# One-hots of codes made chunk by chunk, each in one piece, with the field value multiplied in

## The chip, the cores and the metric

The kernel runs on one core of a Trainium2 chip. The metric is the device time of the whole program in microseconds, the median of several runs. The engines are named as in the profile: PE is TensorE (its matmuls; PEld its weight loads), DVE is VectorE, ACT is ScalarE, POOL is GpSimd, and SP is the engine that issues most of the transfers.

## What is computed

Two layers of a graph network over 6,250 nodes of 128 features and 100,000 edges that are sorted by their target node. Cut to what matters:

```python
h = jnp.maximum(_layernorm(x, axis=-1), 0.0)

def _layer(h, edge_feats, src, dst, deg, iso, Wn, Ws, Wi, num_nodes):
    msg = (h[src] + edge_feats) @ Wn.T
    agg = jax.ops.segment_sum(msg, dst, num_segments=num_nodes)
    agg = agg / jnp.maximum(deg, 1.0)[:, None]
    self_msg = jnp.where(iso[:, None], h @ Wi.T, h @ Ws.T)
    x = agg + self_msg
    return jnp.where(x >= 0, x, RRELU_SLOPE * x)
...
h = _layer(node_feats, edge_feats, src, dst, deg, iso, Wn0, Ws0, Wi0, num_nodes)
h = _layer(h, edge_feats, src, dst, deg, iso, Wn1, Ws1, Wi1, num_nodes)
...
x = x + h
```

The sums over edges are linear, so the kernel sums features first and multiplies by the weights afterwards, once for each block of 256 nodes.

## The kernel before

The edges lie in 66 groups of 1,536 edges, a group in 12 chunks of 128. Source rows are summed in one of two ways. The **gathered** groups (34 to 65 in layer 0, 43 to 65 in layer 1) fetch the rows h[src] from memory: POOL issues one indirect transfer for each chunk (L830), 374 in layer 0 (31 groups of 12, and 2 for the tail) and 266 in layer 1, into a ring of three buffers; PE sums them with small float32 matmuls (L1508). The **dense** groups fetch nothing. For them the kernel counts how often each source node goes to each target node, and multiplies the table of counts by all rows of h, which stay in SBUF as three bfloat16 parts.

The counting is what the change touches. A source node is a lane (0 to 127), a tile and one of three fields; three fields share an int32 word of the table `packed` at bits 0, 8 and 16. For each chunk PE multiplies a one-hot of lanes (128 edges x 128) by a one-hot of codes (128 edges x 238, a code being tile and target column), L1495:

```python
pe.wait_ge(k_hot, c // HB + 1)
at_least(pe, k_add, c - 1)
nc.tensor.matmul(p_cnt[c % 2], lane_hot[i][:, :, k], code_hot[i][:, :, k], start=True, stop=True
                 ).then_inc(k_cnt, 1)
```

DVE adds the result into `packed` (`add_counts`, L1213). The value of an edge, 1, 256 or 65536, has to be in one of the two factors. DVE makes the one-hots for a batch of HB = 4 chunks at once, in four steps of the function `hots`: the lanes' one-hots (L1181, 128x512), the codes' in two halves (L1186, 128x476 each), and a multiplication of the lanes' by the values (L1191, 128x512). In both one-hots the number of the chunk within the batch is the innermost index, so the 238 columns that one matmul streams lie 8 bytes apart, and so do the 128 columns of its weights. There are two buffers of each, used by batches in turn.

The order on each engine is written by a planner in Python (`make_plan`) as a list of ticks, one tick for each chunk: 456 chunks in layer 0, 60 in layer 1. In tick t PE does chunk t, then what the planner has put there: a group's sums (L1508), their placing (L1530 to L1533), products of the counted blocks with the rows of h (L1563, 4,500 matmuls in all), transposes and weights of finished blocks (L1570 to L1576). DVE in tick t first adds the counts of chunk t-1, then does sums, block rows and one-hots of groups (L1226, L1233), and last one step of `hots` for the next batch. The waits tie the two engines: chunk t waits until DVE has added chunk t-2 (`k_add`), and the first chunk of a batch waits for its fourth step of `hots` (`k_hot`). During the first ticks DVE also splits h into its three parts (L1171, L1173, 128x1280). ACT unpacks the bytes of `packed` into bfloat16 pieces for the products (L945).

Before the ticks the tables of lanes, codes and values are computed for all 516 chunks (`lane_tab`, `code_tab`, `val_tab`); the constants to compare with are made by POOL (`iota_lane`, `iota_code`). Layer 1 starts when all blocks of layer 0 are stored.

Of the kernel before, what the change touches and what calls it, by code (L numbers as in the profile page):

```python
# [6 lines left out]
def gnn_program(nc, x, src, dst, edge_attr, Wn0, Ws0, Wi0, Wn1, Ws1, Wi1, out):  # L7
    fp32 = mybir.dt.float32
    bf16 = mybir.dt.bfloat16
# [7 lines left out]
    P = 128  # L17
# [102 lines left out]
    def chunk_of(i):  # L120
        return CHUNKS * GROUP_ORDER[i // CHUNKS] + i % CHUNKS
# [209 lines left out]
    with ctx:  # L331
        def sb(name, shape, dt=fp32):
            return ctx.enter_context(nc.sbuf_tensor(name, shape, dt))

        def sem(name):
            return ctx.enter_context(nc.semaphore(name))
# [34 lines left out]
        def step_parts(layer, part, k):  # L371
# [19 lines left out]
        lane_tab = sb("lane_tab", [P, NC], bf16)  # L391
        code_tab = sb("code_tab", [P, NC], bf16)
        val_tab = sb("val_tab", [P, NC], bf16)
        c_off = sb("c_off", [1, CHUNKS * GROUPS], i32)
        mixed_i = sb("mixed_i", [1, 1], i32)
        iota = sb("iota", [P, WIN])
        iota_lane = sb("iota_lane", [P, P, HB], bf16)
        iota_code = sb("iota_code", [P, CODES, HB], bf16)
        LANE_W, CODE_W, UNIT_W = P * HB // 2, CODES * HB // 2, CHUNKS * U
# [4 lines left out]
        code_hot = [hot_space[:, 2 * LANE_W + i * CODE_W:2 * LANE_W + (i + 1) * CODE_W].bitcast(bf16).rearrange(  # L404
            "p (l k) -> p l k", k=HB) for i in range(2)]
        unit_hot = [hot_space[:, hots_w + i * UNIT_W:hots_w + (i + 1) * UNIT_W].rearrange(
# [99 lines left out]

        k_lane = sem("k_lane")
        k_hot = sem("k_hot")
# [49 lines left out]
        def at_least(engine, s, value):  # L558

            if value > 0:  # L560
                engine.wait_ge(s, value)
# [251 lines left out]
        def _(pool):  # L813
# [6 lines left out]
                      allow_small_or_imprecise_dtypes=True)  # L820
            pool.iota(iota_code[:, :, :], pattern=[[1, CODES], [0, HB]], base=0, channel_multiplier=0,
                      allow_small_or_imprecise_dtypes=True).then_inc(s_const, 1)
# [193 lines left out]
        def _(dve):  # L1016
# [159 lines left out]
            def hots(batch, step):  # L1176

                c, i = chunk_of(HB * batch), batch % 2
                if step == 0:
                    at_least(dve, k_cnt, HB * (batch - 1))  # L1180
                    dve.tensor_tensor(lane_hot[i][:, :, :], iota_lane[:, :, :],  # L1181
                                      lane_tab[:, c:c + HB].unsqueeze(1).broadcast_to([P, P, HB]),
                                      ALU.is_equal).then_inc(k_lane, 1)
                elif step < 3:
                    at = slice((step - 1) * CODES // 2, step * CODES // 2)
                    dve.tensor_tensor(code_hot[i][:, at, :], iota_code[:, at, :],  # L1186
                                      code_tab[:, c:c + HB].unsqueeze(1).broadcast_to([P, CODES // 2, HB]),
                                      ALU.is_equal)
                else:
                    dve.wait_ge(k_lane, batch + 1)  # L1190
                    dve.tensor_tensor(lane_hot[i][:, :, :], lane_hot[i][:, :, :],  # L1191
                                      val_tab[:, c:c + HB].unsqueeze(1).broadcast_to([P, P, HB]),
                                      ALU.mult).then_inc(k_hot, 1)

# [250 lines left out]
        def _(pe):  # L1445
# [45 lines left out]
            def chunk(c):  # L1491
                pe.wait_ge(k_hot, c // HB + 1)
                at_least(pe, k_add, c - 1)
                i, k = c // HB % 2, c % HB
                nc.tensor.matmul(p_cnt[c % 2], lane_hot[i][:, :, k], code_hot[i][:, :, k], start=True, stop=True  # L1495
                                 ).then_inc(k_cnt, 1)
# [174 lines left out]
```

## Time and profile before

| | |
|---|---|
| median of three runs | 1106.3 us (1104.64 to 1106.66) |
| the profiled execution | 1105.7 us, its span 1103.8 us |
| PE busy | 921.4 us, 83% of the span |
| PE weight loads | 703.1 us, 64% |
| DVE busy | 664.3 us, 60% |
| ACT busy | 533.2 us, 48% |
| POOL busy | 652.9 us, 59% |
| granted clock of PE | 0.932 of full speed, mean |

A busy share is the union of the records of an engine. A record of PE holds the time through the array too, so the starts of consecutive matmuls stand closer than their durations; on DVE records overlap in the same way by some 0.08 us. The time that an operation takes from the ones behind it is therefore read from start to start. The chunks run from 60.4 to 793.8 us of the span; layer 0 ends at about 698 us.

### The profile page before, as it was taken

The page shows a single profiled execution, that of the slowest core. Times are in us where ns is not written, and L with a number is a line of the kernel's source. Part 1 is how long each engine was busy: PE and PEld are TensorE (multiplying, and loading weights), DVE is VectorE, ACT ScalarE, POOL GpSimd, SP SyncE. Part 2 cuts the span into 40 slices and gives each one's busy share as a digit, 9 for nine tenths or more (in the row PEclk, how much of TensorE's full clock was granted, in tenths as well). Part 3 has the DMA queues.
Part 4 walks back from the last instruction along what each step waited for, and adds up shares of the span by engine and source line. Part 5 has one row for each costly group of instructions (what it writes and reads, how often), then busy time and mean ns, then how long its engine had stood idle before and what let it go on. Part 6 is the DMA issues. An engine that isn't in the chain of part 4 may idle for free. (4 is left out here: it accounts for less than half of the span.)

```text
span 1103.8 us, 25717 instructions
## 1 busy us (share of the span) xinstructions
PE 921.4 (83%) x8790; PEld 703.1 (64%) x8790; DVE 664.3 (60%) x2150; ACT 533.2 (48%) x535; POOL 652.9 (59%) x652
## 2 busy tenths in 40 slices
PE   2136889898798988979989897297999999999994
PEld 1113657576565665747757575275788888888883
DVE  5988777776867767878777777567522222222214
ACT  6811524444243442445451641862476767666641
POOL 2077777776767566757665000777777777576600
PEclk9985899899898999989989898699999999999998
DMA  5354867877677676788685430422266768576511
GB/s 162 117 160 134 246 190 211 232 222 195 185 207 221 166 229 179 219 233 233 197 229 144 141 101 21 119 61 81 63 172 191 228 183 239 150 229 185 164 48 34
DMA packets 230518, 185.39 MB, mean 168 GB/s; under 512 B 18994, under 2 KB 206962, under 8 KB 230388
## 3 DMA queue, kind: packets, MB, share of 16 engines
q1 hardware_dynamic: 206702, 138.54, 42.9%
q0 software_dynamic: 20480, 41.98, 14.5%
q10 hardware_dynamic: 3206, 3.20, 1.0%
q8 instruction: 74, 1.21, 0.5%
q14 instruction: 56, 0.46, 0.1%
HBM read 143.88 MB, written 39.77 MB: 166 GB/s over the span
## 5 line engine op out<-in xcount | busy, mean ns | idle before, releaser
L830 POOL DMA_INDIRECT rows_space<-h_rows,idx x640 | 645.4, 1008 | 400.2 <-issue 187.1
L1563 PE MATMUL p_all<-x_space,space 128*128 128x256 bf16 x4500 | 578.8, 278 | 22.1 <-ACT x_space L945 13.3
L1563 PEld LDWEIGHTS p_all<-x_space,space 128*128 128x128 bf16 x4500 | 451.0, 101 | 116.0 <-issue 17.6
L945 ACT ACTIVATE x_space<-space 128x2176 bf16<-128x2176 uint8 x180 | 349.7, 1976 | 45.0 <-PE p_all L1563 26.6
L1213 DVE TENSOR_TENSOR space<-space,p_all 128x238 f32 x516 | 203.8, 395 | 158.0 <-PE p_all L1495 121.7
L1495 PE MATMUL p_all<-hot_space 128*128 128x238 bf16 x516 | 191.9, 375 | 107.8 <-DVE space L1213 57.4
L928 ACT ACTIVATE u_sb<-p_all 128x257 f32<-128x257 f32 (+2 forms) x89 | 28.2, 317 | 282.2 <-PE p_all L1508 264.4
L1495 PEld LDWEIGHTS p_all<-hot_space 128*128 128x128 bf16 x516 | 58.5, 114 | 161.2 <-issue 90.5
L1508 PE MATMUL p_all<-rows_space,hot_space 128*32 128x129 f32 (+1 forms) x2844 | 116.0, 299 | 0.9 <-issue 0.2
L1289 DVE SCALAR_TENSOR_TENSOR y<-p_all,met,mean 128x128 f32<-128x128 f32 x100 | 30.3, 344 | 138.3 <-ACT mean L968 138.3
L1508 PEld LDWEIGHTS p_all<-rows_space,hot_space 128*32 128x32 f32 x2844 | 79.2, 118 | 33.4 <-issue 31.9
L1186 DVE TENSOR_TENSOR hot_space<-iota_code,code_tab 128x476 bf16<-128x476 bf16 x258 | 100.4, 389 | 0.0
L1243 DVE TENSOR_TENSOR acc<-acc,p_all 128x160 f32<-128x160 f32 (+6 forms) x132 | 38.2, 296 | 80.7 <-PE p_all L1533 80.7
L962 ACT ACTIVATE hT<-p_all 128x256 f32<-128x256 f32 x50 | 19.1, 381 | 109.4 <-PE p_all L1570 100.2
L968 ACT ACTIVATE mean<-p_all,rdeg 128x128 f32<-128x128 f32 x100 | 31.0, 361 | 82.1 <-PE p_all L1576 72.4
L1576 PE MATMUL p_all<-wsT,hT 128*128 128x256 f32 x200 | 65.2, 411 | 0.0
L956 ACT ACTIVATE space<-space 128x2176 int32<-128x2176 int32 x29 | 57.0, 2012 | 0.5
L1181 DVE TENSOR_TENSOR hot_space<-iota_lane,lane_tab 128x512 bf16<-128x512 bf16 x129 | 53.1, 412 | 2.2 <-issue 2.2
L1191 DVE TENSOR_TENSOR hot_space<-hot_space,val_tab 128x512 bf16<-128x512 bf16 x129 | 53.0, 410 | 0.0
L1226 DVE TENSOR_TENSOR hot_space<-iota,rel 128x384 f32<-128x384 f32 x89 | 48.5, 545 | 0.0
L1575 PE MATMUL p_all<-wnT,agg 128*128 128x128 f32 x200 | 44.0, 304 | 1.9 <-ACT hT L962 1.9
L1575 PEld LDWEIGHTS p_all<-wnT,agg 128*128 128x128 f32 x200 | 34.5, 210 | 6.4 <-ACT hT L962 2.8
(143 smaller groups left out, 542.8 us busy)
## 6 DMA issues: line engine op xcount, KB each, us to landing
rows_space<-in_edge_attr SPq DMA_DIRECT2D x260, 192.0 KB
count_units<-space SPq DMA_DIRECT2D x24, 1088.0 KB
space<-count_units SPq DMA_DIRECT2D x24, 1088.0 KB, 8.7
rows_space<-h_rows,idx POOLq DMA_INDIRECT x640
h_in<-h_rows SPq DMA_DIRECT2D x50, 128.0 KB
e_in<-e_sums SPq DMA_DIRECT2D x50, 128.0 KB
h_rows<-x_space SPq DMA_DIRECT2D x5, 640.0 KB, 3.3
e_sums<-acc SPq DMA_DIRECT2D x25, 128.0 KB, 1.7
```

Source lines behind the costliest of these rows:

```text
L830: pool.indirect_dma_start(out=to[:, q, :], out_offset=None, in_=h_dram[layer][:, :], in_offset=bass.IndirectOffsetOnAxis(ap=idx[:, s, q:q ...
L945: act.activation(piece_sb[:, n % PIECES, 0:g, half * UNIT_C:(half + 1) * UNIT_C], packed_u8[:, 0:g, at:at + UNIT_C, r], ACT.Copy).then_inc ...
L956: act.activation(packed[:, :, at:at + UNIT_C], packed[:, :, at:at + UNIT_C], ACT.Copy, scale=0.0).then_inc(k_clear, 1)
L1181: dve.tensor_tensor(lane_hot[i][:, :, :], iota_lane[:, :, :], lane_tab[:, c:c + HB].unsqueeze(1).broadcast_to([P, P, HB]), ALU.is_equal).t ...
L1186: dve.tensor_tensor(code_hot[i][:, at, :], iota_code[:, at, :], code_tab[:, c:c + HB].unsqueeze(1).broadcast_to([P, CODES // 2, HB]), ALU. ...
L1191: dve.tensor_tensor(lane_hot[i][:, :, :], lane_hot[i][:, :, :], val_tab[:, c:c + HB].unsqueeze(1).broadcast_to([P, P, HB]), ALU.mult).then ...
L1213: dve.tensor_tensor(into, into, p_cnt[i % 2].rearrange("p (g w) -> p g w", w=CW), ALU.add).then_inc(k_add, 1)
L1495: nc.tensor.matmul(p_cnt[c % 2], lane_hot[i][:, :, k], code_hot[i][:, :, k], start=True, stop=True).then_inc(k_cnt, 1)
L1508: ins = nc.tensor.matmul(p_u[U * j:U * j + U, at:at + width], unit_hot[i][:, k, j, :], table[:, SLOTS * j + k, :], start=(k == 0), stop=(k ...
L1563: ins = nc.tensor.matmul(p_prod[mg % 2], h_parts[:, part, GT * r + g, :], piece_sb[:, n % PIECES, g, :], start=(r == 0 and i == 0), stop=( ...
L1575: nc.tensor.matmul(p_blk[j][:, 0:D], pairs[:, :, j], wnT[:, layer, :], start=True, stop=True)
L1576: ins = nc.tensor.matmul(p_blk[j][:, D:3 * D], hT[:, j, :], wsT[:, layer, :], start=True, stop=True)
```

## The change

The one-hot of codes of a chunk now lies in one piece: `code_hot` is [128, 4, 238] in place of [128, 238, 4]. It is made chunk by chunk by one `tensor_scalar` with two operands of one value per partition: equal to the chunk's code, times the chunk's value. So the values go into the codes' one-hots, and the multiplication of the lanes' one-hots goes. The lanes' one-hots stay as they were, made for four chunks at once in step 0. `code_tab` and `val_tab` become float32 (`code_tab` lies in the space of `lo_all`, whose values are used up by then in the branch that runs). `k_hot` counts chunks in place of batches: PE waits for the one-hots of its own chunk. Each step of `hots` waits until the chunk that used its part of the buffer is counted. `iota_code` has one copy of the numbers in place of four.

```diff
--- before.py
+++ after.py
@@ -389,20 +389,20 @@
         sval = sb("sval", [P, GROUPS])
         NC = CHUNKS * DENSE[1]
         lane_tab = sb("lane_tab", [P, NC], bf16)
-        code_tab = sb("code_tab", [P, NC], bf16)
-        val_tab = sb("val_tab", [P, NC], bf16)
+        code_tab = lo_all[:, :, :].rearrange("p q s -> p (q s)")[:, 0:NC]
+        val_tab = sb("val_tab", [P, NC])
         c_off = sb("c_off", [1, CHUNKS * GROUPS], i32)
         mixed_i = sb("mixed_i", [1, 1], i32)
         iota = sb("iota", [P, WIN])
         iota_lane = sb("iota_lane", [P, P, HB], bf16)
-        iota_code = sb("iota_code", [P, CODES, HB], bf16)
+        iota_code = sb("iota_code", [P, CODES], bf16)
         LANE_W, CODE_W, UNIT_W = P * HB // 2, CODES * HB // 2, CHUNKS * U
         hots_w = 2 * LANE_W + 2 * CODE_W
         hot_space = sb("hot_space", [P, hots_w + 3 * UNIT_W])
         lane_hot = [hot_space[:, i * LANE_W:(i + 1) * LANE_W].bitcast(bf16).rearrange("p (l k) -> p l k", k=HB)
                     for i in range(2)]
         code_hot = [hot_space[:, 2 * LANE_W + i * CODE_W:2 * LANE_W + (i + 1) * CODE_W].bitcast(bf16).rearrange(
-            "p (l k) -> p l k", k=HB) for i in range(2)]
+            "p (k l) -> p k l", k=HB) for i in range(2)]
         unit_hot = [hot_space[:, hots_w + i * UNIT_W:hots_w + (i + 1) * UNIT_W].rearrange(
             "p (k j r) -> p k j r", k=SLOTS, r=U) for i in range(3)]
         LO = CHUNKS * GROUPS
@@ -504,7 +504,6 @@
         s_tables = sem("s_tables")
         s_mark = sem("s_mark")
 
-        k_lane = sem("k_lane")
         k_hot = sem("k_hot")
         k_cnt = sem("k_cnt")
         k_add = sem("k_add")
@@ -818,7 +817,7 @@
                       allow_small_or_imprecise_dtypes=True)
             pool.iota(iota_lane[:, :, :], pattern=[[1, P], [0, HB]], base=0, channel_multiplier=0,
                       allow_small_or_imprecise_dtypes=True)
-            pool.iota(iota_code[:, :, :], pattern=[[1, CODES], [0, HB]], base=0, channel_multiplier=0,
+            pool.iota(iota_code[:, :], pattern=[[1, CODES]], base=0, channel_multiplier=0,
                       allow_small_or_imprecise_dtypes=True).then_inc(s_const, 1)
             pool.wait_ge(s_ident0, 1)
             pool.affine_select(out=ident[:, :], in_=ident[:, :], compare_op=ALU.not_equal, fill=1.0,
@@ -1176,21 +1175,13 @@
             def hots(batch, step):
 
                 c, i = chunk_of(HB * batch), batch % 2
+                at_least(dve, k_cnt, HB * (batch - 2) + (HB if step == 0 else step + 1))
                 if step == 0:
-                    at_least(dve, k_cnt, HB * (batch - 1))
                     dve.tensor_tensor(lane_hot[i][:, :, :], iota_lane[:, :, :],
                                       lane_tab[:, c:c + HB].unsqueeze(1).broadcast_to([P, P, HB]),
-                                      ALU.is_equal).then_inc(k_lane, 1)
-                elif step < 3:
-                    at = slice((step - 1) * CODES // 2, step * CODES // 2)
-                    dve.tensor_tensor(code_hot[i][:, at, :], iota_code[:, at, :],
-                                      code_tab[:, c:c + HB].unsqueeze(1).broadcast_to([P, CODES // 2, HB]),
                                       ALU.is_equal)
-                else:
-                    dve.wait_ge(k_lane, batch + 1)
-                    dve.tensor_tensor(lane_hot[i][:, :, :], lane_hot[i][:, :, :],
-                                      val_tab[:, c:c + HB].unsqueeze(1).broadcast_to([P, P, HB]),
-                                      ALU.mult).then_inc(k_hot, 1)
+                dve.tensor_scalar(code_hot[i][:, step, :], iota_code[:, :], code_tab[:, c + step:c + step + 1],
+                                  val_tab[:, c + step:c + step + 1], ALU.is_equal, ALU.mult).then_inc(k_hot, 1)
 
             offsets = {}
 
@@ -1489,10 +1480,10 @@
             nc.tensor.transpose(p_all[0:1, 6, 400:400 + FULL], s_worst[0:FULL, :], ident[0:FULL, 0:FULL]).then_inc(s_worst_t, 1)
 
             def chunk(c):
-                pe.wait_ge(k_hot, c // HB + 1)
+                pe.wait_ge(k_hot, c + 1)
                 at_least(pe, k_add, c - 1)
                 i, k = c // HB % 2, c % HB
-                nc.tensor.matmul(p_cnt[c % 2], lane_hot[i][:, :, k], code_hot[i][:, :, k], start=True, stop=True
+                nc.tensor.matmul(p_cnt[c % 2], lane_hot[i][:, :, k], code_hot[i][:, k, :], start=True, stop=True
                                  ).then_inc(k_cnt, 1)
 
             def event_sums(n, kind, s, side):
```

On DVE, one batch well inside layer 0, before. Names as above; `ISA` is work of DVE's sequencer on addresses, `place` the one-hot of a group's columns, `acc` the sums of a block.

```order
L1181 TENSOR_TENSOR hot_space<-iota_lane,lane_tab 128x512 [waits k_cnt]
L1213 ISA [waits k_add,k_cnt]
L1213 TENSOR_TENSOR space<-space,p_all 128x17x14
L1260 MEMSET acc_d 1x256 [waits e_out0]
L1261 MEMSET acc 128x256
L1186 TENSOR_TENSOR hot_space<-iota_code,code_tab 128x476
L1213 ISA [waits k_add,k_cnt]
L1213 TENSOR_TENSOR space<-space,p_all 128x17x14
L1186 TENSOR_TENSOR hot_space<-iota_code,code_tab 128x476
L1213 ISA [waits k_add,k_cnt]
L1213 TENSOR_TENSOR space<-space,p_all 128x17x14
L1191 TENSOR_TENSOR hot_space<-hot_space,val_tab 128x512 [waits k_lane]
```

The same place after the change (L1180, L1183, L1190 and L1204 are L1181, L1186, L1199 and L1213 of before):

```order
L1180 TENSOR_TENSOR hot_space<-iota_lane,lane_tab 128x512 [waits k_cnt]
L1183 TENSOR_SCALAR hot_space<-iota_code,lo_all,val_tab 128x238
L1204 ISA [waits k_add,k_cnt]
L1204 TENSOR_TENSOR space<-space,p_all 128x17x14
L1251 MEMSET acc_d 1x256 [waits e_out0]
L1252 MEMSET acc 128x256
L1183 TENSOR_SCALAR hot_space<-iota_code,lo_all,val_tab 128x238 [waits k_cnt]
L1204 ISA [waits k_add,k_cnt]
L1204 TENSOR_TENSOR space<-space,p_all 128x17x14
L1183 TENSOR_SCALAR hot_space<-iota_code,lo_all,val_tab 128x238 [waits k_cnt]
L1204 ISA [waits k_add,k_cnt]
L1204 TENSOR_TENSOR space<-space,p_all 128x17x14
```

What moved: step 0 now makes the lanes' one-hots and also the first chunk's codes; each of the next three ticks makes one chunk's codes where it made a half of four, and the 128x512 multiplication in the fourth tick is gone.

The start of the ticks on DVE, before: the first batch, then tick 0 and the beginning of the second batch.

```order
L1181 TENSOR_TENSOR hot_space<-iota_lane,lane_tab 128x512
L1186 TENSOR_TENSOR hot_space<-iota_code,code_tab 128x476 x2
L1191 TENSOR_TENSOR hot_space<-hot_space,val_tab 128x512 [waits k_lane]
L1199 TENSOR_LOAD c_off
L1199 ISA x8
L1181 TENSOR_TENSOR hot_space<-iota_lane,lane_tab 128x512 [waits s_h0]
L1213 ISA [waits k_cnt]
L1213 TENSOR_TENSOR space<-space,p_all 128x17x14
L1171 TENSOR_TENSOR x_space<-x_space,space 128x1280 [waits s_part0]
```

The same place after:

```order
L1180 TENSOR_TENSOR hot_space<-iota_lane,lane_tab 128x512
L1183 TENSOR_SCALAR hot_space<-iota_code,lo_all,val_tab 128x238 x4
L1190 TENSOR_LOAD c_off
L1190 ISA x8
L1180 TENSOR_TENSOR hot_space<-iota_lane,lane_tab 128x512 [waits s_h0]
L1183 TENSOR_SCALAR hot_space<-iota_code,lo_all,val_tab 128x238
L1204 ISA [waits k_cnt]
L1204 TENSOR_TENSOR space<-space,p_all 128x17x14
L1170 TENSOR_TENSOR x_space<-x_space,space 128x1280 [waits s_part0]
```

Here the first batch takes four small operations where it took three large ones behind the lanes' one-hots, and the codes of chunk 4 are made in tick 0, ahead of the 128x1280 subtraction.

## Rows read from the trace of the kernel before

**Rows 1.** Busy time by stretch: PE, PEld, DVE, ACT, POOL, then PEclk, DMA share, GB/s.

```profile
60.00:110.00 50.00, 27.84 (x221) 13.90 (x221) 43.82 (x109) 7.47 (x9) 40.25 (x33) 0.66 0.58 158
110.00:698.00 588.00, 513.16 (x5060) 368.13 (x5059) 438.12 (x1469) 245.62 (x245) 347.42 (x345) 0.93 0.66 189
698.00:804.00 106.00, 82.87 (x720) 64.60 (x721) 63.28 (x165) 59.48 (x47) 81.59 (x80) 0.89 0.29 81
804.00:1104.00 300.00, 285.32 (x2721) 247.13 (x2718) 73.32 (x225) 179.14 (x164) 174.85 (x182) 0.98 0.58 167
```

**Rows 2.** Who waited for whom, 110 to 698 us: total, times, longest.

```profile
DVE space L1213 <- PE p_all L1495: 94.8, 114, 2.1
...
POOL rows_space L830 <- PE p_all L1508: 50.6, 16, 6.6
...
PE p_all L1495 <- DVE space L1213: 36.7, 48, 3.6
...
PE p_all L1495 <- DVE hot_space L1191: 25.3, 26, 2.2
```

**Rows 3.** The same view, 60 to 110 us.

```profile
PE p_all L1495 <- DVE hot_space L1191: 20.6, 6, 14.7
```

**Rows 4.** Groups by line: shapes and count, busy us, mean ns, idle before.

```profile
L830 POOL DMA_INDIRECT rows_space<-h_rows,idx x640 | 645.4, 1008 | 400.2 <-issue 187.1 <-DMA h_rows<-y 90.3 <-PE p_all L1508 72.4
L1563 PE MATMUL p_all<-x_space,space 128*128 128x256 bf16 x4500 | 578.8, 278 | 22.1 <-ACT x_space L945 13.3 <-DVE space L1173 8.8
...
L1495 PE MATMUL p_all<-hot_space 128*128 128x238 bf16 x516 | 191.9, 375 | 107.8 <-DVE space L1213 57.4 <-DVE hot_space L1191 48.9
```

**Rows 5.** Timeline of PE: start us, us, line and operation.

```profile
172.98 0.37 PE L1495 MATMUL p_all<-hot_space 128*128 128x238 bf16 x1
173.18 1.16 PE L1563 MATMUL p_all<-x_space,space 128*128 128x256 bf16 x9
174.18 0.37 PE L1495 MATMUL p_all<-hot_space 128*128 128x238 bf16 x1
```

**Rows 6.** Timeline of DVE at 67 us.

```profile
67.47 0.42 DVE L1181 TENSOR_TENSOR hot_space<-iota_lane,lane_tab 128x512 bf16<-128x512 bf16 x1
67.80 0.39 DVE L1213 TENSOR_TENSOR space<-space,p_all 128x238 f32 x1
68.11 0.32 DVE L1233 TENSOR_SCALAR place<-iota,sval 128x160 f32<-128x160 f32 x1
68.35 0.39 DVE L1186 TENSOR_TENSOR hot_space<-iota_code,code_tab 128x476 bf16<-128x476 bf16 x1
68.66 0.39 DVE L1213 TENSOR_TENSOR space<-space,p_all 128x238 f32 x1
```

**Rows 7.** Timeline of DVE in the tables, 52 us.

```profile
52.31 0.70 DVE L1149 TENSOR_TENSOR rows_space<-rows_space 128x516 f32<-128x516 int32 x1
53.04 0.43 DVE L1150 TENSOR_SCALAR rows_space<-rows_space 128x516 f32<-128x516 f32 x1
```

**Rows 8.** Timeline of DVE at 352 us.

```profile
352.26 0.27 DVE L1261 MEMSET acc<- 128x256 f32 x1
352.46 0.17 DVE L1233 TENSOR_SCALAR place<-iota,sval 128x160 f32<-128x160 f32 x1
352.56 0.38 DVE L1186 TENSOR_TENSOR hot_space<-iota_code,code_tab 128x476 bf16<-128x476 bf16 x1
```

**Rows 9.** Timeline of POOL and DVE at 114 and at 540 us.

```profile
114.59 0.94 POOL L830 DMA_INDIRECT rows_space<-h_rows,idx  x1 [0.31 <-issue]
114.68 0.30 DVE L1233 TENSOR_SCALAR place<-iota,sval 128x160 f32<-128x160 f32 x1
...
114.90 0.42 DVE L1181 TENSOR_TENSOR hot_space<-iota_lane,lane_tab 128x512 bf16<-128x512 bf16 x1
...
539.64 1.05 POOL L830 DMA_INDIRECT rows_space<-h_rows,idx  x1 [0.30 <-issue]
...
540.26 0.49 DVE L1233 TENSOR_SCALAR place<-iota,sval 128x160 f32<-128x160 f32 x1
```

## The prediction

> **What bounds the kernel now.** I read the busy times by stretch first, since one share for the whole span hides that the stages differ. The chunks run in the first three stretches [rows 1]. From 60 to 110 us DVE is busy 43.8 of 50 us and PE 27.8: DVE sets the pace. From 110 to 698 us PE is busy 513 of 588 us, DVE 438 and POOL 347. From 698 to 804 us PE is busy 83 of 106 us, and behind that 285 of 300: there the products are all that counts, and the change touches none.
>
> The long stretch needs the view of who waited for whom [rows 2]. DVE waited 94.8 us for chunk matmuls of PE, in 114 waits; PE waited 36.7 us for DVE's additions (L1213) and 25.3 us for the last step of a batch's one-hots (L1191), 62 us together. So the two engines lead in turns, each tied to the other within about one tick. As a weight I take PE leading for 94.8 / (94.8 + 62) = 60% of the stretch and DVE for 40%. That is a choice: a wait shows who was late at that moment, and the chain behind it may cross over. The stretch holds 420 chunks, 1.40 us each. POOL is the third candidate. It waited 50.6 us for ring buffers in the stretch [rows 2], so it has that much in hand and no more.
>
> **PE: the chunk's matmul.** A chunk matmul takes 375 ns for 238 columns, a product's 278 ns for 256 columns [rows 4]. From start to start, a chunk holds PE for 173.18 - 172.98 = 0.20 us, and nine products take 174.18 - 173.18 = 1.00 us, 0.111 each [rows 5]. Both differences are about 0.09 us. The bfloat16 values that a product streams lie side by side, those of a chunk 8 bytes apart; that is what I take for the cause. In one piece, 238 columns should take 238 / 256 x 0.111 = 0.10 us, a gain of 0.09 us. I give it only at the upper clock level (2.4 GHz): a granted clock of 0.93 [rows 1] between 1.2 and 2.4 GHz means that 14% of the time is at the lower, where streaming takes longer anyway. So 0.86 x 0.09 = 0.077 us a chunk. The weights stay strided. Bounds: 0 if the stride isn't the cause, 0.09 if the clock doesn't matter.
>
> The Trainium skill ("SBUF — State Buffer", in the section on the DMA port swizzle, the note on cachelines) says that reads go at full rate as long as two fall into each 16-byte line. Eight bytes apart is just that, and by this rule the matmul would gain nothing; the rows above look otherwise, and the measurement decides.
>
> **DVE: four steps by four others.** Before, a batch costs, from start to start [rows 6]: lanes 67.80 - 67.47 = 0.33, two halves of codes at 68.66 - 68.35 = 0.31 each, and the multiplication, of the lanes' shape, 0.33. That is 1.28 us, 0.32 a chunk. After, it is 0.33 / 4 = 0.08 a chunk and one operation of 128x238 with two values per partition. The trace has none in bfloat16, so I build it. An operation on one tensor of float32 takes 0.43 us where one on two tensors takes 0.70, both 516 wide [rows 7]: 0.27 / 516 = 0.52 ns an element less, so it does two elements in the time of one, about 0.52 ns each. L1233, 160 wide with one value per partition, holds DVE for 0.22 us [rows 9] (114.90 - 114.68), and behind a memset only 0.10 [rows 8]; 160 elements at one rate of 1.04 ns would need 0.17, so it too runs at the double rate: 0.08 of streaming and 0.14 fixed. Bfloat16 halves the time again for operations on two tensors: 512 wide 0.42 [rows 6] against 0.70. If both hold, 238 elements take 0.06, with the fixed part 0.20. That gives 0.28 a chunk in place of 0.32, 0.04 less, which is the value I use. Bounds: if only one of the two holds, 0.12 + 0.14 + 0.08 = 0.34, 0.02 more; if neither, 0.47, 0.15 more; and behind operations that leave the read path free, down to 0.16. A second value per partition may cost something, at most another 0.10 as I judge it from 0.22 against 0.10.
>
> **The wait at a batch's start.** Before, the first chunk of a batch waits for DVE's last step of the tick just ahead. After, every chunk's codes are ready four ticks ahead and the lanes' four or more. PE's waits for L1191 can go: 25.3 us in the long stretch [rows 2] and 20.6 in the first [rows 3], of which 14.7 is one wait for the very first batch, ahead of all ticks, and stays. Much of it only changes its name, since PE still may not pass the addition of chunk t-2. Between 0 and 25.3 I take 10 us in the long stretch and nothing in the first, where DVE is the bound. The new waits for `k_cnt` in front of each codes' operation ask for a chunk whose addition stands ahead in the same queue and has waited for more: they cost nothing.
>
> **Hidden edits.** The two tables are written once, by the same operations with float32 in place of bfloat16 outputs; 516 wide, an output of float32 from one tensor takes 0.43 [rows 7], so a change there is a few tenths of a us at most. The smaller `iota_code` shortens POOL's work ahead of the ticks, which lies beside DVE's preparation; nobody gains.
>
> **The sum.** First stretch: 37 chunks x 0.04 = 1.5 us, DVE's. Long stretch: 420 x (0.6 x 0.077 + 0.4 x 0.04) = 420 x 0.062 = 26 us, and 10 for the batch starts. Third stretch: 60 chunks x 0.6 x 0.077 = 3 us. Last stretch: nothing, the same products at 95% busy. Together 40 us. The profiled execution took 1105.7 us, 0.6 below the median, so 1065 there and **1066 us** for the median.
>
> How far can it go? POOL's 374 gathers of layer 0 take 1.008 us and 0.30 of issue each [rows 4, 9], 489 us; with 50.6 us of waiting in hand they cap what layer 0 can lose. With the 3 to 5 us of layer 1 that is about 57 at most, 1049. The likeliest case's own range is 1046 to 1085.
>
> **Rivals.**
> *The matmul gets no faster* (the strided weights or something else is the cause, not the stride of the columns). Then the PE term goes: 1.5 + 420 x 0.4 x 0.04 = 7, and 10, 18 together: 1088. For it: L1495 differs from L1563 in more than the stride. Against it: the record and the spacing differ by the same 0.09. Chance 12%.
> *The new operation runs at one element per cycle.* With 0.15 more a chunk: +5.5 in the first stretch, 420 x (0.4 x 0.15 - 0.6 x 0.077) = +6 in the long one, -10 and -3: 1105, no change. Against it: L1233's 0.10 [rows 8]. Chance 10%.
> *POOL is held up* (this one ends slower). A one-tensor operation at the double rate and POOL's descriptor writing can hold each other: at 540 us L1233 took 0.49 in place of 0.30, and the gather beside it 1.05 in place of 0.94 [rows 9]. There are 89 of L1233; the change adds 516. If each of layer 0's 374 gathers lost 0.20, that is 75 us, 24 more than POOL has in hand: 1130. From 0.135 each (50.6 / 374) it turns the sign. Against it: at 114 us L1233 lies wholly within a gather and neither is longer [rows 9]. Chance 8%.
> The Trainium skill ("SBUF — State Buffer", "Who interferes with whom") has this as a rule: a DVE instruction in a two-port mode and GpSimd exclude each other for the whole of an instruction. One of the two places in the rows agrees and one doesn't.
> *The clock falls.* If PE stands idle more, the granted clock may drop. At 0.83 in place of 0.93 in the long stretch, PE's share of the time grows by 588 x 0.6 x (0.93 / 0.83 - 1) = 42 us, and the gain is gone. The clock goes with the busy share: 0.66 at 56%, 0.89 at 78%, 0.93 at 87% [rows 1]. But PE's busy time falls with the span, (513 - 38) / (588 - 36) = 86%, so it should hold. Chance 7%.
>
> **How the numbers follow.** The case of the sum has 63%. The range 1045 to 1098 takes in nearly all of it, the first rival and some of the clock's. A difference below 0.2% is about what a measurement of this kernel can't tell from none. Faster: 63 + 12, and a part of the second and fourth, 82%; same 5%; slower 13%, POOL's 8% and the worse halves of the two others.
>
> **What would show it.** Right: the chunk's matmul at about 0.28 us, and 0.10 to 0.11 from its start to the next; the codes' operation at about 0.28 as a record, 0.20 from start to start; no waits of PE for `hots`; more waiting of PE for L1213's successor, less of DVE for PE; POOL's waits for ring buffers down from 50.6 to 10 to 15 us; the last stretch as long as before. Wrong: a matmul still at 0.37, a codes' operation at 0.45 or more, gathers longer on average than 1.008 us, or a granted clock well below 0.93 between 110 us and the end of layer 0.

## The result, and the profile after

The changed kernel takes 1092.9 us in the median (1091.4 to 1094.5) against 1105.5 of the kernel before (1103.4 to 1106.7): ratio 0.989, 95% interval 0.987 to 0.991, 12.5 us faster. The prediction had 1066 us, 40 us faster, with a range of 1045 to 1098. The sign came true and the time lies in the range, but less than a third of the forecast gain is there.

Busy time by stretch, columns as in [rows 1]. Layer 0 now ends at about 686 us:

```profile
60.00:110.00 50.00, 25.43 (x223) 12.94 (x223) 45.73 (x121) 7.85 (x10) 39.95 (x34) 0.90 0.59 154
110.00:686.00 576.00, 478.67 (x5059) 362.11 (x5058) 440.66 (x1573) 243.50 (x243) 335.39 (x344) 0.93 0.68 193
686.00:794.00 108.00, 82.25 (x729) 66.61 (x730) 64.31 (x179) 62.78 (x49) 82.70 (x84) 0.84 0.30 83
794.00:1092.00 298.00, 284.69 (x2712) 246.04 (x2709) 73.21 (x225) 177.43 (x163) 173.31 (x181) 0.97 0.59 167
```

PE lost 34 us of busy time in the long stretch (513 to 479), DVE none (438 to 441), and the stretch is only 12 us shorter, where 36 were forecast. The third stretch, forecast 3 us shorter, is 2 us longer (108 against 106), at a granted clock of 0.84 against 0.89. The groups by line, columns as in [rows 4]:

```profile
L1204 DVE TENSOR_TENSOR space<-space,p_all 128x238 f32 x516 | 204.2, 396 | 141.9 <-PE p_all L1486 86.1 <-issue 51.2 <-ACT space L955 3.7
L1183 DVE TENSOR_SCALAR hot_space<-iota_code,lo_all,val_tab 128x238 bf16<-128x238 bf16 x516 | 176.6, 343 | 0.0
L1486 PE MATMUL p_all<-hot_space 128*128 128x238 bf16 x516 | 145.9, 286 | 131.0 <-DVE space L1204 114.3 <-DVE hot_space L1183 14.0 <-issue 0.7
```

The timelines of PE and of DVE give what an operation holds from start to start:

```profile
171.87 0.27 PE L1486 MATMUL p_all<-hot_space 128*128 128x238 bf16 x1
171.97 1.15 PE L1554 MATMUL p_all<-x_space,space 128*128 128x256 bf16 x9
```

```profile
177.36 0.34 DVE L1183 TENSOR_SCALAR hot_space<-iota_code,lo_all,val_tab 128x238 bf16<-128x238 bf16 x1
177.61 0.39 DVE L1204 TENSOR_TENSOR space<-space,p_all 128x238 f32 x1
```

The matmul is as forecast: its mean went from 375 to 286 ns, and it takes 0.10 us from its start to the next in place of 0.20. The new operation on DVE holds the engine 0.25 us, not 0.20 (254 ns is the median over the 362 places where the next operation follows at once). That makes 0.08 + 0.25 = 0.33 a chunk where it was 0.32. The waits in the whole span, for which the groups of before have the two sides [rows 4]: PE waited 57.4 us for the additions (L1213) and now waits 114.3 (L1204); its waits for one-hots went from 48.9 to the one of 14.0 at the start. The group of L1183 shows 0.0 us of idle time ahead of it, so the new waits for `k_cnt` cost nothing, as forecast.

The entry `issue` in the first line above has grown: DVE stood idle 51.2 us ahead of the additions with nothing to wait for that the view knows. The kernel before had 28.9 us of it, though more idle time ahead of the additions in all:

```profile
L1213 DVE TENSOR_TENSOR space<-space,p_all 128x238 f32 x516 | 203.8, 395 | 158.0 <-PE p_all L1495 121.7 <-issue 28.9 <-ACT space L956 5.8
```

DVE's timeline at 298 us shows such a place. It is the fourth tick of a batch: the codes' operation ends at 298.38, and the addition starts 0.78 us later:

```profile
297.97 0.41 DVE L1183 TENSOR_SCALAR hot_space<-iota_code,lo_all,val_tab 128x238 bf16<-128x238 bf16 x1
299.16 0.40 DVE L1204 TENSOR_TENSOR space<-space,p_all 128x238 f32 x1 [0.78 <-issue]
```

Between them in program order stand the rows that the order of the start, ahead of the prediction, shows as `TENSOR_LOAD c_off` and `ISA x8`: `load_offsets`, which puts the four offsets of a batch into DVE's registers, with a bounds check for each. (The order of one batch ends just ahead of them, and the eight `ISA` are these checks, not work on addresses.) They run on DVE's sequencer (DVEq), so no busy time of DVE counts them. The view of their line in the changed kernel, durations as min/median/max ns:

```profile
L1190 DVEq FUSED_REGOPS  x516: 183/183/190, 60.2 to 777.4; - x172
L1190 DVEq SEQ_ASSERT  x516: 23/23/23, 60.4 to 777.6; - x172
L1190 DVEq TENSOR_LOAD <-c_off x129: 337/343/1040, 59.8 to 776.1; - x129
```

By the records alone a batch costs 0.34 + 4 x (0.183 + 0.023) = 1.17 us of the sequencer, 0.29 a chunk, 151 us in all; with the gaps between the records it is 1.46 us from the start of the load to the end of the last check (median of the 129 batches). While the sequencer does this it hands DVE's engine nothing; the engine has only what was queued ahead. The change took the 0.33 us multiplication from that place and put 0.25 there. The kernel before has the same 129 loads with the same checks.

Theory A: DVE leads most ticks by its engine's time, and PE's gain was mostly hidden. Theory B: the weights of the prediction hold, and something else ate the gain. Theory C, formed after the first four runs: that something is DVE's sequencer.

### The profile page after: what moved, and what is told of

Same layout as the page of the kernel before. It is cut to its first block and busy times, and to the rows that moved or that the text cites. A ratio compares the mean times of both kernels' runs of the same rounds, so it can differ in the third digit from the quotient of the medians.

```text
span 1092.5 us, 25846 instructions
## 1 busy us (share of the span) xinstructions
PE 883.3 (81%) x8790; PEld 697.0 (64%) x8790; DVE 669.0 (61%) x2279; ACT 533.1 (49%) x535; POOL 638.0 (58%) x652
## 5 line engine op out<-in xcount | busy, mean ns | idle before, releaser
L829 POOL DMA_INDIRECT rows_space<-h_rows,idx x640 | 632.2, 988 | 404.1 <-issue 187.4
L1554 PE MATMUL p_all<-x_space,space 128*128 128x256 bf16 x4500 | 565.0, 277 | 22.3 <-ACT x_space L944 13.4
L1554 PEld LDWEIGHTS p_all<-x_space,space 128*128 128x128 bf16 x4500 | 446.2, 100 | 89.6 <-issue 17.6
L1204 DVE TENSOR_TENSOR space<-space,p_all 128x238 f32 x516 | 204.2, 396 | 141.9 <-PE p_all L1486 86.1
L1486 PE MATMUL p_all<-hot_space 128*128 128x238 bf16 x516 | 145.9, 286 | 131.0 <-DVE space L1204 114.3
L1183 DVE TENSOR_SCALAR hot_space<-iota_code,lo_all,val_tab 128x238 bf16<-128x238 bf16 x516 | 176.6, 343 | 0.0
L1499 PEld LDWEIGHTS p_all<-rows_space,hot_space 128*32 128x32 f32 x2844 | 79.3, 118 | 24.1 <-issue 16.5
L1180 DVE TENSOR_TENSOR hot_space<-iota_lane,lane_tab 128x512 bf16<-128x512 bf16 x129 | 53.4, 414 | 1.8 <-issue 1.8
L1521 PE MATMUL p_all<-place,u_sb 128*128 128x160 f32 x132 | 33.0, 334 | 3.8 <-ACT u_sb L927 1.8
```

Source lines behind the costliest of these rows:

```text
L829: pool.indirect_dma_start(out=to[:, q, :], out_offset=None, in_=h_dram[layer][:, :], in_offset=bass.IndirectOffsetOnAxis(ap=idx[:, s, q:q ...
L1183: dve.tensor_scalar(code_hot[i][:, step, :], iota_code[:, :], code_tab[:, c + step:c + step + 1], val_tab[:, c + step:c + step + 1], ALU.i ...
L1204: dve.tensor_tensor(into, into, p_cnt[i % 2].rearrange("p (g w) -> p g w", w=CW), ALU.add).then_inc(k_add, 1)
L1499: ins = nc.tensor.matmul(p_u[U * j:U * j + U, at:at + width], unit_hot[i][:, k, j, :], table[:, SLOTS * j + k, :], start=(k == 0), stop=(k ...
L1554: ins = nc.tensor.matmul(p_prod[mg % 2], h_parts[:, part, GT * r + g, :], piece_sb[:, n % PIECES, g, :], start=(r == 0 and i == 0), stop=( ...
```

## Experiments

Times are medians, each compared with the kernel before on the same chip, which took 1105.4, 1107.2 and 1106.7 us in the three sets of four.

### 1. PE's part undone (e1_pe_slow)

```diff
+            strided = wsT[:, :, :].bitcast(bf16).rearrange("p a b -> p (a b)").rearrange("p (l k) -> p l k", k=HB)[:, 0:CODES, 1]
...
-                nc.tensor.matmul(p_cnt[c % 2], lane_hot[i][:, :, k], code_hot[i][:, k, :], start=True, stop=True
+                nc.tensor.matmul(p_cnt[c % 2], lane_hot[i][:, :, k], strided, start=True, stop=True
```

> The changed kernel, with one thing undone: PE streams 238 columns that lie 8 bytes apart, from the constant weights, and not the codes' one-hot of the chunk (so the counts and the output are others; every instruction and wait stays). If the stride is the cause, the chunk's matmul goes back from 0.286 to 0.375 us and its spacing from 0.10 to 0.19. Theory A (DVE sets the pace in most ticks, PE's 0.09 a chunk was mostly hidden): 3 to 12 us slower than the changed kernel, about 1096 to 1105. Theory B (PE leads 60% of the ticks, as the prediction had it, and something else ate the gain): 25 to 35 us slower, about 1118 to 1128. If the stride is not the cause, the matmul stays at 0.286 and the time at 1093.

Measured 1109.4 us (1106.1 to 1113.5), ratio 1.003 (1.002 to 1.005): 16.5 us slower than the changed kernel. The group of the matmul:

```profile
L1490 PE MATMUL p_all<-wsT,hot_space 128*128 128x238 bf16 x516 | 191.2, 374 | 111.9 <-DVE space L1204 95.9 <-DVE hot_space L1183 14.0 <-issue 0.3
```

374 ns with other data and another tensor: the stride of the columns is the cause of the slow matmul. (The run has one wait more, once, ahead of the first chunk, until the constant weights are there; PE's idle time for one-hots is 14.0 us as in the changed kernel, so it cost nothing.) The price of the stride, 16.5 us, lies between the two theories. The run also shows that all else in the change, taken together, made the kernel 4 us slower than before.

### 2. PE's part alone (e2_before_pe_fast)

```diff
+            packed_codes = iota_code[:, :, :].rearrange("p l k -> p (l k)")[:, 0:CODES]
...
-                nc.tensor.matmul(p_cnt[c % 2], lane_hot[i][:, :, k], code_hot[i][:, :, k], start=True, stop=True
+                nc.tensor.matmul(p_cnt[c % 2], lane_hot[i][:, :, k], packed_codes, start=True, stop=True
```

> The kernel before, with only PE's part of the change: PE streams 238 columns that lie side by side, from a constant, in place of the one-hot of codes (the counts and the output are others; DVE's four steps and all waits stay). Matmul at about 0.28 us. Theory A: 3 to 12 us faster than before, 1094 to 1103. Theory B: 25 to 35 us faster, 1071 to 1081.

Measured 1088.8 us (1088.4 to 1091.9), ratio 0.985 (0.983 to 0.987): 16.6 us faster than before, and 4 us faster than the whole change. The matmul took 292 ns in the mean, against 375. From both sides PE's part is worth 16.5 us, of 516 x 0.09 = 46 us of PE's time. Neither theory had the size. (Theory B takes 60% of the 46; the prediction's own term for PE, with the clock's share taken off, is 420 x 0.6 x 0.077 + 3 = 22 us.)

### 3. The wait by batch (e3_batch_wait)

```diff
-                pe.wait_ge(k_hot, c + 1)
+                pe.wait_ge(k_hot, c // HB * HB + HB)
```

> The changed kernel, but PE waits again for all four chunks' one-hots of a batch before the first of them. If the earlier codes were worth the 10 us of the prediction, this gives them back: 1100 to 1106. If those waits only changed their name to waits for the additions, as the 82 us of waiting for L1204 suggest: 1093 to 1096, with the waits for L1204 down and waits for L1183 of 15 to 25 us in their place.

Measured 1098.5 us (1092.7 to 1099.4), ratio 0.993 (0.990 to 0.995). The earlier codes are worth 5.6 us here by the medians, between the two expectations; a difference of two such ratios is known to some 3 us. The view of waits shows a second thing:

```profile
DVE space L1204 <- PE p_all L1486: 106.1, 122, 2.3
...
DVE space L1204 <- issue: 30.5, 34, 1.9
```

The idle time by issue is back near the 28.9 us of the kernel before, though DVE's operations are those of the changed kernel and the time is longer. So the step from 28.9 to 51.2 us isn't a loss of its own; it comes with the earlier codes and PE's earlier matmuls, and goes with them. The traces, below, show what stands behind the name.

### 4. One value per partition (e4_one_scalar)

```diff
-                                  val_tab[:, c + step:c + step + 1], ALU.is_equal, ALU.mult).then_inc(k_hot, 1)
+                                  None, ALU.is_equal).then_inc(k_hot, 1)
```

> The changed kernel, whose codes' operation only compares (one value per partition; the multiplication by the value is left out, so all edges count as field 0). The operation takes 0.34 us as a record and 0.25 from start to start with two values. If the second value per partition costs, it falls to 0.28 and 0.20, and with DVE leading most ticks (theory A) 516 x 0.05 = 26 us of DVE's time bring 12 to 20 us: 1073 to 1081. With DVE leading 40% (theory B) 8 to 10: 1083. If the second value costs nothing, the operation stays at 0.34 and the time at 1093.

Measured 1087.7 us (1085.4 to 1091.6), ratio 0.984 (0.982 to 0.987). DVE's timeline in this run:

```profile
304.23 0.28 DVE L1183 TENSOR_SCALAR hot_space<-iota_code,lo_all 128x238 bf16<-128x238 bf16 x1
304.42 0.39 DVE L1204 TENSOR_TENSOR space<-space,p_all 128x238 f32 x1
```

With one value the operation holds DVE for 0.19 us (193 ns in the median, against 254), near the 0.20 that the prediction had worked out; the second value with its multiplication costs 0.06. But 31 us less of DVE's work gave 5 us. PE's time counts for a third and DVE's for a sixth, so half of what a tick loses on both goes to neither. Theory A falls, since DVE's engine isn't the bound either. The idle time by issue was 53.0 us in this run, and this led to theory C.

### 5. The sequencer relieved, after (e5_after_bare_load)

```diff
-                    c_off[0:1, c:c + HB], engines=[mybir.EngineType.DVE], min_val=0, max_val=RING - 1)[1]
+                    c_off[0:1, c:c + HB], engines=[mybir.EngineType.DVE], min_val=0, max_val=RING - 1,
+                    skip_runtime_bounds_check_because="an offset is a count of columns modulo RING")[1]
```

> The changed kernel; the loads of four offsets a batch into DVE's registers keep the load and lose the bounds checks (8 sequencer operations, about 1.1 us a batch; the offsets are in bounds as computed). Theory C (DVE's sequencer holds the engine: the shorter operation ahead of it no longer covers the load, DVE's idle time by issue rose from 28.9 to 51.2 us): that idle time falls below 10 us and the time by 15 to 30 us, to 1063 to 1078. If that idle time hid behind PE anyway: 1088 to 1093.

Measured 1054.7 us (1053.0 to 1055.4), ratio 0.952 (0.950 to 0.954): 38 us faster than the changed kernel, more than expected, with no operation of any engine changed. The waits:

```profile
PE p_all L1487 <- DVE space L1205: 87.6, 89, 5.1
...
DVE space L1205 <- PE p_all L1487: 72.2, 102, 2.8
...
DVE space L1205 <- issue: 6.0, 14, 1.4
```

DVE's idle time by issue went from 51.2 to 6.0 us. This is the fastest kernel of the study with all of the computation, 4.8% faster than before.

### 6. The sequencer relieved, before (e6_before_bare_load)

The same edit on the kernel before.

> The kernel before, with the same bounds checks left out. Theory C says that the longer multiplication covered more of the load there, so the gain is smaller than on the changed kernel by what the change lost to it, some 4 to 8 us: 1088 to 1095, from 28.9 us of idle time by issue. Were the loss of the change elsewhere, both kernels would gain the same.

Measured 1087.7 us (1087.1 to 1091.2), ratio 0.984 (0.981 to 0.986): 19.5 us faster than before. The difference of the two gains, 38 and 19.5, is larger than expected. Without the checks the change is worth 1087.7 - 1054.7 = 33 us, and with them 12.5.

### 7. The load moved (e7_load_after_lanes)

```diff
-                            if at % HB == HB - 1:
+                            if at % HB == 0:
                                 load_offsets(batch)
```

> The changed kernel; the load of the offsets, with its checks, stands in the first tick of a batch, behind the lanes' and the first codes' operation (0.59 us of DVE's work in the queue ahead of it) and not behind the fourth tick's 0.25. If only the cover matters (theory C), the idle time by issue halves and the time falls by 4 to 10 us, to 1083 to 1089. If the sequencer's own 1.5 us a batch counts wherever it stands, no change from 1093.

Measured 1083.5 us (1081.3 to 1085.0), ratio 0.979 (0.977 to 0.981): 9.5 us faster than the changed kernel with every instruction kept. The idle time by issue:

```profile
DVE space L1204 <- issue: 26.3, 44, 1.5
```

It halved, as theory C had it: the place of the load matters, by what the engine has to do meanwhile. But 29 us more come only when the work itself goes.

### 8. One codes' operation of four (e8_one_codes_of_four)

```diff
-                dve.tensor_scalar(code_hot[i][:, step, :], iota_code[:, :], code_tab[:, c + step:c + step + 1],
-                                  val_tab[:, c + step:c + step + 1], ALU.is_equal, ALU.mult).then_inc(k_hot, 1)
+                if step == 0:
+                    dve.tensor_scalar(code_hot[i][:, step, :], iota_code[:, :], code_tab[:, c + step:c + step + 1],
+                                      val_tab[:, c + step:c + step + 1], ALU.is_equal, ALU.mult).then_inc(k_hot, 1)
...
-                pe.wait_ge(k_hot, c + 1)
+                pe.wait_ge(k_hot, c // HB + 1)
...
-                nc.tensor.matmul(p_cnt[c % 2], lane_hot[i][:, :, k], code_hot[i][:, k, :], start=True, stop=True
+                nc.tensor.matmul(p_cnt[c % 2], lane_hot[i][:, :, k], code_hot[i][:, 0, :], start=True, stop=True
```

> The changed kernel with three of four codes' operations of a batch left out (all four chunks use the first one's, so the counts and the output are others). DVE has 0.19 us less a chunk, 98 us in all. From the run with one value per partition, 31 us less of DVE's work gave 5.3 us, so about a sixth: 1076. If DVE were the bound in 40% of the ticks, as the prediction had it, about 39: 1054.

Measured 1086.9 us (1083.4 to 1090.5), ratio 0.982 (0.980 to 0.985): 98 us less of DVE's engine time bring 6 us. The idle time by issue grew to 69.0 us:

```profile
DVE space L1205 <- issue: 69.0, 76, 2.1
```

What the engine no longer does in the fourth tick, it waits for the sequencer. This is such a tick; nothing of the one-hots stands between the memset and the addition, and still the additions start 1.91 us apart:

```profile
299.09 0.40 DVE L1205 TENSOR_TENSOR space<-space,p_all 128x238 f32 x1
299.49 0.27 DVE L1276 MEMSET acc<- 128x256 f32 x1
301.00 0.40 DVE L1205 TENSOR_TENSOR space<-space,p_all 128x238 f32 x1 [1.24 <-issue]
```

The expectation, a sixth of the 98 us, promised 11 us too much.

### 9 to 12. The prediction's terms without the sequencer's checks

The edits of experiments 1, 2, 3 and 4, each together with that of 5.

> The changed kernel without the bounds checks (1054.7), and PE streams columns 8 bytes apart again, from the constant weights (counts and output are others). With the checks this step cost 16 us of the 46 us of PE's time. If DVE's sequencer was what hid the rest (theory C), it costs more here, 25 to 35 us as the prediction's weight of 60% has it: 1080 to 1090. If PE's part is worth about a third wherever it stands: 1070.

> The kernel before without the bounds checks (1087.7), and PE streams columns side by side from a constant (counts and output are others). Theory C: 25 to 35 us less, 1053 to 1063. A third of PE's time as with the checks: 1071.

> The changed kernel without the bounds checks, but PE waits for all four chunks' one-hots of a batch before the first. With the checks this gave back 5.5 us. With PE free to run ahead more often it should count for at least that: 1060 to 1066. If the wait only changes its name: 1055.

> The changed kernel without the bounds checks, whose codes' operation only compares (the value is left out, all edges count as field 0): 0.06 us less of DVE's engine time a chunk, 31 us in all. With the checks this gave 5 us. With the sequencer out of the way DVE's engine counts for 20 to 40% of it, 6 to 12 us: 1043 to 1049. If only the sequencer ever mattered on DVE: 1053 to 1055.

| term | with the checks | without |
|---|---|---|
| PE's part, undone in the changed kernel | 16.5 us (1092.9 to 1109.4) | 27.9 us (1054.7 to 1082.7, ratio to before 0.978) |
| PE's part, alone on the kernel before | 16.6 us (1105.4 to 1088.8) | 22.6 us (1087.7 to 1065.2, ratio 0.962) |
| waits by chunk in place of by batch | 5.6 us (1098.5 to 1092.9) | 10.4 us (1065.1, ratio 0.963, to 1054.7) |
| DVE's operations, put into the kernel with PE's part, waits by batch | 9.8 us slower (1088.8 to 1098.5) | none (1065.2 to 1065.1) |
| 0.06 us less of DVE's work a chunk, 31 us | 5.2 us (1092.9 to 1087.7) | 1.0 us (1054.7 to 1053.7, ratio 0.951) |
| the whole change | 12.5 us | 33.0 us |

The bare pair closes: 22.6 us for PE's part and 10.4 for the waits are the 33.0 of the whole change, with nothing left for DVE's operations. With the checks the same two would be 16.6 + 5.6 = 22.2, and the whole gave 12.5: some 10 us were given back, the 9.8 of the table. Each of these differences is known to some 3 us, so the 1.0 us isn't told from none, nor safely from the 5.2; the 9.8 against none is clear of it.

The traces show in which tick it happens. The table adds up the time from one addition on DVE to the next over layer 0, 113 batches, by the step of `hots` that stands between the two; step 3 has the load of the offsets behind it. (Starts of L1213, or L1204 and L1205 in the other kernels, one profiled execution each.)

| us over 113 batches | step 0 | step 1 | step 2 | step 3 and load | sum |
|---|---|---|---|---|---|
| before | 133.5 | 140.0 | 129.1 | 222.9 | 625.5 |
| before, PE's part alone (2) | 130.7 | 136.9 | 123.0 | 220.0 | 610.6 |
| changed, waits by batch (3) | 156.0 | 127.0 | 112.8 | 221.8 | 617.7 |
| changed | 156.9 | 122.4 | 112.6 | 222.6 | 614.5 |
| changed, load behind step 0 (7) | 228.7 | 130.1 | 112.3 | 131.8 | 603.0 |
| changed, one codes' operation of four (8) | 154.2 | 112.5 | 106.8 | 235.3 | 608.7 |
| before, no checks, PE's part (10) | 154.3 | 150.9 | 137.2 | 152.0 | 594.5 |
| changed, no checks, waits by batch (11) | 173.8 | 141.1 | 128.2 | 147.4 | 590.4 |

With the checks the tick with the load takes 1.87 to 1.95 us in the median, whatever DVE's engine does in it: the multiplication of 0.33 us, the codes' 0.25 or nothing. In it the addition starts 0.33 us after the end of the last check in the middle half of the batches, before and after the change alike, and the chunk's matmul has ended 1.3 and 1.6 us ahead of the addition in the median. DVE is idle 93 us (before) and 101 us (after) in these ticks of layer 0. Of that, 75 and 79 us end within 0.36 us of the last check, with the matmul done for longer; the view of waits puts 46 and 37 of them down to PE. So the sequencer was what ended last in most of these ticks, and "issue" names only a part of it. The fourth tick of the changed kernel is no longer and no shorter than that of the kernel before (222.6 against 222.9 us); the shorter operation there gains nothing. From experiment 2 to 3, where only DVE's operations and their waits differ, step 0, which now holds two operations, costs 25 us, steps 1 and 2 give back 20, and step 3 gives back nothing (+2). Without the checks (10 to 11) the same swap costs 20 in step 0 and gives back 10, 9 and 5. The swap is thus 11 us worse with the checks, some 6 of them in step 3 and some 6 in step 0; single traces carry 2 or 3 us of noise. Experiment 7 gains because the two operations of step 0 then run beside the sequencer's work: steps 0 and 3 together fall from 379.5 to 360.5 us.

## Why the prediction was right or wrong

**The matmul.** Right in mechanism and size: 0.20 to 0.10 us from start to start. By the Trainium skill ("SBUF — State Buffer", "Door 1: The DMA port swizzle", the note on cachelines) columns 8 bytes apart should have cost nothing; experiments 1 and 2 show 0.09 us for 238 of them, and the measurement decides.

**DVE's operation.** For one value per partition the case that both rates hold was right, 0.19 us. The second value costs 0.06, within the 0.10 that the prediction allowed and left out. So DVE got 0.01 us a chunk more work, where 0.04 less was forecast. The measured 0.25 is also close to what the prediction's case of one rate gives, 0.12 + 0.14; whether the second value has a price of its own or slows the streaming, no run here tests. The Trainium skill ("VectorE: DVE Perf Modes", "Mode 4×_2P — both tricks at once") has four elements a cycle for an operation on one bfloat16 tensor, which at its 0.96 GHz is an estimate of 0.06 us for 238 elements. With the 0.14 fixed of the prediction that is 0.20, and the 0.19 us for one value agree.

**The step that failed** is DVE's term with the weights behind it. The prediction priced DVE's operations evenly, 0.04 us less in each chunk, and reckoned DVE's lead by its engine's time, PE leading 60% of the ticks and DVE 40%, as if a tick of DVE were the sum of its operations. The four ticks of a batch are not alike. In the fourth the sequencer's register work, 1.46 us on which no busy time is shown, sets the length of 1.9 us, and a shorter operation there gains nothing; the first got a second operation and grew. The rows of the prediction had no group for the sequencer, and the 94.8 us of DVE's waits for PE [rows 2], from which it took the weight of 60%, hold some 46 us that were the sequencer's. The view of waits had "issue" with 28.9 us, and the order of the start had `ISA x8` in plain sight. The sum by its three terms, each measured on the way from the kernel before to the changed one:
- PE's term, 22 us of the 40 (19 in the long stretch, 3 in the third), measured 16.6. Without the checks it is 23 by one route and 28 by the other.
- DVE's term, forecast as 8 us gained (6.7 and 1.5), measured as 9.8 us lost, and as nothing either way without the checks. This is 18 of the 28 us that are missing.
- The waits at a batch's start, 10 us, measured 5.6, and 10.4 without the checks.

So the sizes for PE and for the waits were good for a kernel that had no third claimant. DVE's engine time has no price per us here: 31 us less were worth 5.2 with the checks and 1.0 without, and 98 us less were worth 6.

**The rivals.** The matmul did get faster. The new operation takes 0.25 us; with one element at a time it would be 0.25 + 0.14 = 0.39 by the prediction's parts. POOL wasn't held up: its gathers took 988 ns in the mean against 1008 [rows 4]. The rule of the Trainium skill ("SBUF — State Buffer", "Who interferes with whom") that the prediction went by shows no cost for POOL here, with 516 more operations of the kind that it names. The clock held at 0.93 in the long stretch, as forecast, but its link to the busy share didn't: the changed kernel has 0.90 with PE busy for 51% (60 to 110 us) and 0.84 at 76% (686 to 794). The true rival was one that the prediction did not have: the sequencer.

**The signs.** Of those named as "right", the matmul, PE's waits for `hots` (the one of the start stays), the trade of waits between PE and DVE and the last stretch (298 us against 300) came out. Two did not: the codes' operation, 0.34 as a record and 0.25 from start to start, and POOL's waits for ring buffers, which were to fall from 50.6 to 10 to 15 us in layer 0 and measured 53.5.

**The cap.** POOL had 50.6 us in hand. The fastest kernel (experiment 5) took layer 0 down by some 44 us (the first gather of layer 1 starts at 648 us, in the kernel before at 692), and POOL still waited 20.7 us for PE in layer 0; nothing here met the cap.

## What to carry to other kernels

An engine has two streams of work, its operations and its sequencer's instructions, and busy time shows only the first. Where idle time of an engine is put down to "issue", look at what stands between the two instructions in program order, register loads with their bounds checks above all; here taking eight small register operations out of each batch gave 38 us on the changed kernel and 19.5 on the kernel before, where the change itself gave 12.5. Such work sets the length of the tick that it stands in: a saving of engine time in that tick is lost, and the largest operation costs least there. And don't trust the name of a wait alone: here "issue" grew from 28.9 to 51.2 us while the idle time ahead of the additions fell from 158 to 142, and much of what was put down to PE was the sequencer's; the end of what is named, beside the start of what waited, tells. Before spending a saving, find out if the engine that gives up the time is the one that the tick waits for: PE's 46 us were worth 16.5, 23 or 28 by what else stood in the tick, and DVE's 98 us were worth 6.

## What the runs showed of the hardware

- A bfloat16 matmul streams 238 columns in 0.10 us when they lie side by side and 0.19 to 0.20 when they lie 8 bytes apart; the record grows from 286 to 374 ns in the mean. The weights of these matmuls, 8 bytes apart in both kernels, took 114 ns a load in the mean.
- Loading four int32 values from SBUF into DVE's registers takes 0.34 us, and each bounds check 0.18 + 0.02 us, in the sequencer; with four checks it is 1.46 us from first to last. In a kernel of 129 such loads the checks were worth 19.5 us (before) and 38 us (after).
- A second operand with one value per partition, with its multiplication, costs 0.06 us in a 128x238 bfloat16 `tensor_scalar` (254 against 193 ns from start to start).
